# A two-layer macaron transformer on one core: every second pair's down product in the first layer's FFN made of three fp32r products

## The chip, the cores and the metric

One core of a Trainium2 chip runs the whole program. The metric is the device time of one execution in microseconds. The engines named below are TensorE (PE; PEld are its weight loads), the vector engine (DVE), ScalarE (ACT), GpSimd (POOL) and SyncE (SP), which issues most transfers.

## The reference

The input X holds 32 x 256 tokens of 128 values. Six blocks follow each other, each on a layer norm of X and added to X. The change touches the first and the third of them, which are the same mixture of experts with the same weights:

```python
x = x + 0.5 * L0_ffn(layernorm(x));  x = x + L0_attn(layernorm(x));  x = x + 0.5 * L0_ffn(layernorm(x))
x = x + 0.5 * L1_ffn(layernorm(x));  x = x + L1_attn(layernorm(x));  x = x + 0.5 * L1_ffn(layernorm(x))

def L0_ffn(x):          # 32 routed experts (inner width 64) and 8 that pass x through
    scores = softmax(x @ classifier_weight.T)
    topk_idx = top_k(scores + bias, 6);  w_full = scores at topk_idx, times 2.5, else 0
    out = x * w_full[:, 32:].sum(-1)
    for Wgu, Wd, we in experts:
        gate, up = split(x @ Wgu.T, 2)
        out = out + we[:, None] * (silu(gate) * up @ Wd.T)
```

All experts are computed for all tokens, in fp32; a token's weight for an expert it did not choose is 0.

## The kernel before

`prologue` loads the weights and turns them on TensorE. The gate and up weights are kept as two fp32r parts, high and low (`K.wg`, `K.wu`); the down weights are kept whole, in fp32 (`K.wd`, one 128x128 block for each pair of experts). Its last part on the vector engine prepares weights of the second layer (`b_part`), which SyncE stores in 24 transfers, and takes the statistics of X; a barrier ends the stage.

`l0_ffn` is called twice, as `f1` and `f2`. A call goes over 16 tiles of 512 tokens (`N`), and in a tile over 16 pairs of experts. One pair fills the 128 partitions: 64 inner values of each of two experts. Activations lie transposed, with the 512 tokens along the free dimension, so each product below is 128x128 weights by 128x512. For pair p:

- TensorE makes the gate product into `pg`, then the up product into `pu`. Each is three fp32r products (L385 to L387): high weights by high x, high by low, low by high. Each has two buffers, so gate p waits for silu p-2, and up p for gated p-2.
- ScalarE makes `silu` from `pg` (L452).
- The vector engine makes `gated` = silu x `pu` (L478) and, one step of its loop later, `hid` = gated x `wide` (L486), where `wide` holds the routing weights of the two experts, broadcast by SyncE's transfers.
- TensorE adds the down product of `hid` into `po` (L436). It is one product in fp32; the trace records two matmuls for it. It is issued LAG = 2 pairs later, behind up p+2. `hid` has HB = 4 buffers.

The order is written out by hand for each engine, in a loop over p in which each tile t also carries work of its neighbours. The transposes of the next tile's x go with p = 1, its logits with p = 3, the transposes of the last tile's output with p = 5, and those of the routing weights with p = 12. The vector engine has `norm` of the next tile at p = 0, `center` at 4, `finish` (of the last tile) at 6, `write` and `softmax` at 7, `new_stats` at 8, `topk` at 9, `strike` at 10, `zero_weight` at 12 and `zero_experts` at 14. ScalarE has the exp of the routing at p = 5, which needs another function table than silu, and the copy of the last tile's `po` into `outT` (L447) at p = 2, after the last down product of that tile. After tile 15 the loop is run once more with the rest of that tile only.

Of the kernel before, what the change touches and what calls it, by code (L numbers as in the profile page):

```python
# [5 lines left out]
F32 = mybir.dt.float32  # L6
# [8 lines left out]
P = 128  # L15
D = 128
# [133 lines left out]
class FfnWeights:  # L150


    def __init__(self, nc, K, c, cls_w, down):
        ET, H = cls_w.shape
        ER, _, I = down.shape
        pairs = ER // 2
        sb = lambda nm, s, dt=F32: c.enter_context(nc.sbuf_tensor(nm, s, dt))
        K.ER, K.ET, K.I, K.pairs = ER, ET, I, pairs
        K.wg = [sb(f"wg{k}", [P, ER, I], F32R) for k in "hl"]
        K.wu = [sb(f"wu{k}", [P, ER, I], F32R) for k in "hl"]  # L160
        K.wd = sb("wd", [P, pairs, D])
        K.wc = sb("wc", [P, ET])
        K.bias = sb("cls_bias", [P, ET])


def prologue(nc, K, T, W):
# [10 lines left out]
    with ExitStack() as c:  # L177
# [8 lines left out]
        per = K.tiles // loads  # L186
        s = c.enter_context(semaphores(nc, "load", [
            "ones_set", "ident_set", "identb_set", "gu_loaded", "d_loaded", "c_loaded", "b_loaded", "turned", "high_ready", "copied",
            "moe_loaded", "cut", "earlier_set", "pad_set", "spare_set", "part_ready", "rows_placed"]
            + [f"x_loaded{i}" for i in range(loads)]))  # L190
        block = c.enter_context(nc.Block())
        jobs = ER // 4 + pairs // 4 + 1
# [91 lines left out]
        @block.vector  # L284
        def _(v):
            v.memset(W.ones[:], 1.0)
            v.memset(W.ones3[:], 1.0)
            v.memset(W.ones8[:], 1.0)
            for j in range(jobs - 1):
                v.wait_ge(s["high_ready"], j + 1)  # L290
                if j < ER // 4:
                    for (to, frm), (high, _) in zip(places(1, j), places(0, j)):
                        m = v.tensor_tensor(to, frm, high.bitcast(F32), ALU.subtract)
                    m.then_inc(s["copied"], 1)
            v.wait_ge(s["turned"], jobs)
            v.tensor_copy(K.wc[:], ps[(jobs - 1) % 2][:, 0, 0:ET]).then_inc(s["copied"], 1)
            v.wait_ge(s["moe_loaded"], MOE_LOADS)
            for i in range(3):
                src = b_raw if i == 0 else b_rest
                v.tensor_copy(b_part[i][:], src[:]).then_inc(s["part_ready"], 1)  # L300
                v.wait_ge(s["part_ready"], i + 1)
                if i < 2:
                    v.tensor_tensor(b_rest[:], src[:], b_part[i][:], ALU.subtract).then_inc(s["cut"], 1)
                    v.wait_ge(s["cut"], i + 1)
            v.tensor_copy(W.rs[:], rs_one[:].to_broadcast([E, P]))
            v.tensor_scalar(W.n2g[:], W.n2g[:], 0.5, None, ALU.mult)
            v.tensor_scalar(W.n2b[:], W.n2b[:], 0.5, None, ALU.mult)
            for i in range(loads):
                v.wait_ge(s[f"x_loaded{i}"], 16)
                for t in range(i * per, (i + 1) * per):  # L310
                    v.bn_stats(K.stats[:, t, :], K.X[:, t, :])


def l0_ffn(nc, K, name):
# [3 lines left out]
    N = G * P  # L318
    n = K.tiles // G
    TOPK, SCALE = 6, 2.5  # L320
    HB, LAG = 4, 2
    WIDE = 4
    TURN_W = 12
    PAD = 8 - TOPK
    with ExitStack() as c:
# [14 lines left out]
        silu = [sb(f"silu{i}", [P, N]) for i in range(2)]  # L340
        gated = [sb(f"gated{i}", [P, N]) for i in range(2)]
        hid = [sb(f"hid{i}", [P, N]) for i in range(HB)]
        outT, y, ysum = sb("outT", [P, N]), sb("y", [P, G, D]), sb("ysum", [P, G, D])
        pg = [ps(f"pg{i}", [P, N]) for i in range(2)]
        pu = [ps(f"pu{i}", [P, N]) for i in range(2)]
# [1 line left out]
        s = c.enter_context(semaphores(nc, name, (  # L347
            "pad_set", "xn_ready", "xn_turned", "xT_ready", "logits_done", "logits_read", "exp_done", "w_ready", "zero_ready",
            "w_turned", "wT_ready", "w_stored", "gate_done", "up_done", "silu_done", "gated_done", "hid_done",
            "xTl_ready", "down_done",  # L350
            "outT_ready", "out_turned", "y_ready", "out_read", "route_chain", "out_chain", "turn",
            *(f"wide_loaded{i}" for i in range(WIDE)))))
        block = c.enter_context(nc.Block())
# [28 lines left out]
        def _(pe):  # L382
# [6 lines left out]
            def body(t, par, prev, cur, nxt):  # L389
                for p in range(pairs):  # L390
                    if cur:
                        k = t * pairs + p
                        b = p % 2
                        x = (xTh[par], xTl[par])
                        pair = slice(2 * p, 2 * p + 2)
                        if p == 0:
                            pe.wait_ge(s["xTl_ready"], t + 1)
                        after(pe, s["silu_done"], k - 1)
                        product(pg[b][:], [w[:, pair, :] for w in K.wg], x).then_inc(s["gate_done"], 1)
                        after(pe, s["gated_done"], k - 1)  # L400
                        product(pu[b][:], [w[:, pair, :] for w in K.wu], x).then_inc(s["up_done"], 1)
                        if p >= LAG:
                            if p == LAG:
                                after(pe, s["outT_ready"], t)
                            down(t, p - LAG)
                    if prev and p < LAG:
                        down(t - 1, pairs - LAG + p)
                    if nxt and p == 1:
                        pe.wait_ge(s["xn_ready"], t + 2)
                        after(pe, s["out_read"], t - 1)  # L410
                        for j in range(G):
                            m = pe.transpose(pm[:, j * P:(j + 1) * P], xn[1 - par][:, j, :], K.ident[:])
                        m.then_inc(s["xn_turned"], 1)
# [19 lines left out]
            def down(t, p):  # L433
                k = t * pairs + p
                pe.wait_ge(s["hid_done"], k + 1)
                pe.matmul(po[:], K.wd[:, p, :], hid[p % HB][:], start=(p == 0), stop=(p == pairs - 1)).then_inc(s["down_done"], 1)  # L436

            slots(pe, n, body)

        @block.scalar  # L440
        def _(act):
            def body(t, par, prev, cur, nxt):
                for p in range(pairs):
                    if prev and p == LAG:
                        act.wait_ge(s["down_done"], t * pairs)
                        after(act, s["out_turned"], t - 1)
                        act.copy(outT[:], po[:]).then_inc(s["outT_ready"], 1)  # L447
                    if cur:
                        k = t * pairs + p
                        act.wait_ge(s["gate_done"], k + 1)  # L450
                        after(act, s["gated_done"], k - 1)
                        act.activation(silu[p % 2][:], pg[p % 2][:], ACT.Silu).then_inc(s["silu_done"], 1)  # L452
                    if nxt and p == 2:
                        act.wait_ge(s["xn_turned"], t + 2)
                        act.copy(xTh[1 - par][:], pm[:])
# [11 lines left out]
        def _(v):  # L467
# [12 lines left out]
            def weigh(t, p):  # L480
# [3 lines left out]
                v.wait_ge(s[f"wide_loaded{p % WIDE}"], 32 * (t * (pairs // WIDE) + p // WIDE + 1))  # L484
                after(v, s["down_done"], k - HB + 1)
                v.tensor_tensor(hid[p % HB][:], gated[p % 2][:], wide[p % WIDE][:], ALU.mult).then_inc(s["hid_done"], 1)  # L486

            def zero_experts(t, par):

# [67 lines left out]
            def body(t, par, prev, cur, nxt):  # L557
                for p in range(pairs):
                    if cur:
                        if p >= 1:  # L560
                            weigh(t, p - 1)
                        gate(t, p)
                    if nxt and p == 0:
                        norm(t + 1, 1 - par)
                    if nxt and p == 4:
# [1289 lines left out]
```

## Time and profile before

| what | us |
|---|---|
| median of 3 runs | 4224.56 (4223.21 to 4228.11) |
| the profiled execution | 4227.21 |
| its span | 4225.5 |
| prologue and first norm, to the first gate product | 0 to 65 |
| first call of `l0_ffn`, to its last copy of `po` | 65 to 677 |
| second call, to its last copy of `po` | 866 to 1476 |
| PE busy | 3403.3 (81%) |
| DVE busy | 3079.4 (73%) |
| ACT busy | 1801.1 (43%) |

Busy time is the union of an engine's instructions. A matmul's end is modelled, and successive matmuls overlap in the records: a product of 512 columns is recorded as about 0.39 us while the next starts 0.23 us after it. So for TensorE the starts are read, not the durations. Where an engine sat idle ahead of an instruction, the row has the idle time and what ended it in brackets.

### The profile page before, as it was taken

Reading aid. Unit: us, or ns where it says so; the run is one execution under the profiler, and the core shown is the slowest. Engines: PE = TensorE matmul, PEld = TensorE weight load, DVE = VectorE, ACT = ScalarE, POOL = GpSimd, SP = SyncE. Lnnn points to the kernel's source line nnn. Section 1 sums busy time; section 2 is a strip of 40 time slices with the busy share of each in tenths; the row PEclk is TensorE's granted clock in tenths of the full one; section 3 lists DMA queues with packets and bytes.
Section 4 is the critical chain, followed back from the end, with each engine's and each line's share of the span. In section 5 each row is a group of like instructions: output and inputs, shape, how many; then the busy total and the mean of one; then the engine's idle time right before and its main releaser. Section 6 shows DMA issues by size and latency. Waiting matters only on the chain. (4 is left out here: it accounts for less than half of the span.)

```text
span 4225.5 us, 68270 instructions
## 1 busy us (share of the span) xinstructions
PE 3403.3 (81%) x18859; PEld 2407.4 (57%) x18859; DVE 3079.4 (73%) x8379; ACT 1801.1 (43%) x3493; POOL 783.2 (19%) x1386
## 2 busy tenths in 40 slices
PE   5999998989999968888888467166588898895590
PEld 3666665556666646666666445144366666665360
DVE  5777776667777768888886645799688888786367
ACT  2333333533333335555555344211255555554362
POOL 0000000000000023222321534000222222223450
PEclk8999998999999979999999578588799999995695
DMA  4333331033333300000000121000000000001212
GB/s 126 110 113 114 111 110 42 0 97 109 111 113 114 103 4 1 0 0 0 0 0 1 55 61 59 28 0 0 4 1 0 0 0 0 0 1 46 59 54 80
DMA packets 155523, 193.20 MB, mean 46 GB/s; under 512 B 27178, under 2 KB 81138, under 8 KB 155378
## 3 DMA queue, kind: packets, MB, share of 16 engines
q1 hardware_dynamic: 144034, 170.96, 13.3%
q0 software_dynamic: 9216, 19.19, 1.3%
q10 hardware_dynamic: 2128, 1.37, 0.1%
q8 instruction: 60, 0.98, 0.1%
q14 instruction: 85, 0.70, 0.1%
HBM read 165.40 MB, written 26.00 MB: 45 GB/s over the span
## 5 line engine op out<-in xcount | busy, mean ns | idle before, releaser
L452 ACT ACTIVATE silu_f<-pg_f 128x512 f32<-128x512 f32 x512 | 306.4, 598 | 727.2 <-PE pg_f L387 726.6
L478 DVE TENSOR_TENSOR gated_f<-silu_f,pu_f 128x512 f32<-128x512 f32 x512 | 350.4, 684 | 278.5 <-PE pu_f L387 198.1
L436 PE MATMUL po_f<-hid_f,wd 128*128 128x512 f32 x1024 | 523.5, 593 | 1.0 <-DVE hid_f L486 0.8
L1305 DVE TENSOR_REDUCE nmax_g1a<-p_g1a 128x2 f32<-128x512 f32 x512 | 349.4, 683 | 113.1 <-PE p_g1a L1037 108.7
L1305 DVE TENSOR_REDUCE nmax_g2a<-p_g2a 128x2 f32<-128x512 f32 x512 | 349.2, 683 | 112.6 <-PE p_g2a L1037 108.2
L486 DVE TENSOR_TENSOR hid_f<-gated_f,wide_f 128x512 f32<-128x512 f32 x512 | 354.4, 692 | 42.3 <-DVE biased_f L535 7.7
L385 PE MATMUL pg_f<-xTh_f,wgh 128*128 128x512 f32 x512 | 367.8, 718 | 0.0
L1204 ACT ACTIVATE probs_g2a<-p_g2a 128x512 f32<-128x512 f32 x512 | 293.0, 596 | 130.8 <-PE p_g2a L1053 130.2
L1204 ACT ACTIVATE probs_g1a<-p_g1a 128x512 f32<-128x512 f32 x512 | 293.0, 596 | 129.7 <-PE p_g1a L1053 129.1
L1009 POOL CAST keysD_g1a<-kw_g1a 32x256 fp32r<-32x256 f32 x512 | 214.0, 418 | 577.3 <-DVE kw_g1a L1264 554.9
L1009 POOL CAST keysD_g2a<-kw_g2a 32x256 fp32r<-32x256 f32 x512 | 214.0, 418 | 576.5 <-DVE kw_g2a L1264 554.1
L376 POOL TENSOR_TENSOR xTl_f<-xT_f,xTh_f 128x512 fp32r<-128x512 f32 x32 | 54.1, 1691 | 1271.9 <-ACT xT_f L456 1271.9
L1053 PE MATMUL p_g1a<-qb_g1a,keysD_g1a 128*128 128x256 f32 x1024 | 262.2, 338 | 0.8 <-ACT probs_g1a L1204 0.3
L1053 PE MATMUL p_g2a<-qb_g2a,keysD_g2a 128*128 128x256 f32 x1024 | 262.2, 338 | 0.8 <-ACT probs_g2a L1204 0.3
L436 PEld LDWEIGHTS po_f<-hid_f,wd 128*128 128x128 f32 x1024 | 187.8, 188 | 52.9 <-DVE hid_f L486 14.4
L1037 PE MATMUL p_g1a<-keysD_g1a,qa_g1a 128*128 128x512 f32 x512 | 208.0, 408 | 1.4 <-DVE nmax_g1a L1305 1.3
L1037 PE MATMUL p_g2a<-keysD_g2a,qa_g2a 128*128 128x512 f32 x512 | 208.0, 408 | 1.3 <-DVE nmax_g2a L1305 1.3
L385 PE MATMUL pu_f<-xTh_f,wuh 128*128 128x512 f32 x512 | 203.0, 397 | 0.0
L387 PE MATMUL pg_f<-xTh_f,wgl 128*128 128x512 f32 x512 | 202.7, 396 | 0.0
L387 PE MATMUL pu_f<-xTh_f,wul 128*128 128x512 f32 x512 | 201.9, 394 | 0.0
L386 PE MATMUL pu_f<-xTl_f,wuh 128*128 128x512 f32 x512 | 200.4, 391 | 0.0
L386 PE MATMUL pg_f<-xTl_f,wgh 128*128 128x512 f32 x512 | 200.1, 391 | 0.0
(540 smaller groups left out, 7644.1 us busy)
## 6 DMA issues: line engine op xcount, KB each, us to landing
wide_f<-wrow_f SPq DMA_DIRECT2D x1024, 128.0 KB, 2.9
xb_g1e<-moe_sorted SPq DMA_DIRECT2D x72, 66.0 KB, 1.9
xb_g2e<-moe_sorted SPq DMA_DIRECT2D x72, 66.0 KB, 1.8
yg_g1e<-moe_result SPq DMA_DIRECT2D x8, 512.0 KB, 4.1
yg_g2e<-moe_result SPq DMA_DIRECT2D x8, 512.0 KB, 4.1
out_dram<-X SPq DMA_DIRECT2D x1, 4096.0 KB, 15.9
wrow_f<-wT_f SPq DMA_DIRECT2D x32, 64.0 KB, 1.6
moe_result<-yb_g1e,xb_g1e POOLq DMA_INDIRECT x72, 2.2
```

The source lines that it names most:

```text
L385: pe.matmul(to, w[0], x[0][:], start=start, stop=False)
L386: pe.matmul(to, w[0], x[1][:], start=False, stop=False)
L387: return pe.matmul(to, w[1], x[0][:], start=False, stop=stop)
L436: pe.matmul(po[:], K.wd[:, p, :], hid[p % HB][:], start=(p == 0), stop=(p == pairs - 1)).then_inc(s["down_done"], 1)
L452: act.activation(silu[p % 2][:], pg[p % 2][:], ACT.Silu).then_inc(s["silu_done"], 1)
L478: v.tensor_tensor(gated[p % 2][:], silu[p % 2][:], pu[p % 2][:], ALU.mult).then_inc(s["gated_done"], 1)
L486: v.tensor_tensor(hid[p % HB][:], gated[p % 2][:], wide[p % WIDE][:], ALU.mult).then_inc(s["hid_done"], 1)
L1009: m = pool.tensor_copy(keysD[par][ROWS * i:ROWS * (i + 1), g, i, :], kw[par][ROWS * i:ROWS * (i + 1), g, :])
L1037: pe.matmul(p1[u % 2][:], qa[par][:, g, r * P:(r + 1) * P], keysD[par][:, g, 2 * pair:2 * pair + 2, :], start=True, stop=True).then_inc(s[ ...
L1053: m = pe.matmul(p2[h % 2][:, kt, :], keysD[par][:, g, i, kt * P:(kt + 1) * P], qb[par][:, g, :], start=True, stop=True)
L1204: act.activation(probs[b % PB][:], p2[b % 2][:], ACT.Exp, scale=SM).then_inc(s["exp_done"], 1)
L1305: v.tensor_reduce(nmax[:, g, r, 2 * pair:2 * pair + 2], p1[u % 2][:], AX.X, ALU.max, negate=True).then_inc(s["nmax_done"], 1)
```

## The change

The down weights of the odd pairs are also kept as a high and a low fp32r part, made in the prologue by the vector engine. For an odd pair, ScalarE casts `hid` to fp32r (`high_part`), the vector engine subtracts that from `hid` (`low_part`), and TensorE adds three fp32r products to `po` (`down_cut`). Even pairs keep the fp32 product. Down products are issued in twos at even p, for the pairs p-4 and p-3; `hid` has 8 buffers, and the copy of `po` moves to p = 3.

```diff
+        K.wd_cut = [sb(f"wd{k}", [P, pairs // 2, D], F32R) for k in "hl"]
...
+            v.tensor_copy(K.wd_cut[0][:], K.wd[:, 1::2, :]).then_inc(s["down_cut"], 1)
+            v.wait_ge(s["down_cut"], 1)
+            v.tensor_tensor(K.wd_cut[1][:], K.wd[:, 1::2, :], K.wd_cut[0][:].bitcast(F32), ALU.subtract)
             v.wait_ge(s["turned"], jobs)
...
-    HB, LAG = 4, 2
+    HB, LAG = 8, 4
...
+        hidh = [sb(f"hidh{i}", [P, N], F32R) for i in range(2)]
+        hidl = [sb(f"hidl{i}", [P, N], F32R) for i in range(2)]
...
                         product(pu[b][:], [w[:, pair, :] for w in K.wu], x).then_inc(s["up_done"], 1)
-                        if p >= LAG:
+                        if p >= LAG and p % 2 == 0:
                             if p == LAG:
                                 after(pe, s["outT_ready"], t)
                             down(t, p - LAG)
-                    if prev and p < LAG:
+                            down_cut(t, p - LAG + 1)
+                    if prev and p < LAG and p % 2 == 0:
                         down(t - 1, pairs - LAG + p)
+                        down_cut(t - 1, pairs - LAG + p + 1)
...
+            def down_cut(t, p):
+                i = p // 2
+                pe.wait_ge(s["hidl_done"], t * (pairs // 2) + i + 1)
+                product(po[:], [w[:, i, :] for w in K.wd_cut], (hidh[i % 2], hidl[i % 2]), start=False,
+                        stop=(p == pairs - 1)).then_inc(s["down_done"], 1)
...
+            def high_part(t, p):
+                i = p // 2
+                act.wait_ge(s["hid_done"], t * pairs + p + 1)
+                after(act, s["down_done"], t * pairs + p - 3)
+                act.copy(hidh[i % 2][:], hid[p % HB][:]).then_inc(s["hidh_done"], 1)
...
-                    if prev and p == LAG:
+                    if prev and p == 3:
                         act.wait_ge(s["down_done"], t * pairs)
...
                         act.activation(silu[p % 2][:], pg[p % 2][:], ACT.Silu).then_inc(s["silu_done"], 1)
+                    if cur and p % 2 == 0 and p > 0:
+                        high_part(t, p - 1)
+                    if prev and p == 0:
+                        high_part(t - 1, pairs - 1)
...
+            def low_part(t, p):
+                i = p // 2
+                v.wait_ge(s["hidh_done"], t * (pairs // 2) + i + 1)
+                after(v, s["down_done"], t * pairs + p - 3)
+                v.tensor_tensor(hidl[i % 2][:], hid[p % HB][:], hidh[i % 2][:].bitcast(F32),
+                                ALU.subtract).then_inc(s["hidl_done"], 1)
...
                         gate(t, p)
+                        if p % 2 == 1 and p > 1:
+                            low_part(t, p - 2)
+                    if prev and p == 1:
+                        low_part(t - 1, pairs - 1)
```

## Rows read from the trace of the kernel before

**Rows 1.** Busy time by stretch, one tile of the second call; us, busy (instructions).

```profile
core 0: us, PE busy (x) PEld busy (x) DVE busy (x) ACT busy (x) POOL busy (x), PEclk, DMA share, GB/s
1058.59:1074.54 15.95, 15.95 (x67) 11.05 (x66) 9.59 (x19) 8.04 (x12) 1.77 (x1) 1.00 0.35 113
1074.54:1088.41 13.87, 13.87 (x54) 9.13 (x53) 12.81 (x36) 3.59 (x6) 0.00 (x0) 1.00 0.30 92
sum 38.10, PE 38.10 PEld 25.89 DVE 28.13 ACT 14.48 POOL 1.77; mean PE 12.70 PEld 8.63 DVE 9.38 ACT 4.83 POOL 0.59
```

**Rows 2.** TensorE in order of time, pair 8: start, us, instruction.

```profile
1077.06 0.40 PE L387 MATMUL pg_f<-xTh_f,wgl 128*128 128x512 f32 x1
...
1077.76 0.39 PE L387 MATMUL pu_f<-xTh_f,wul 128*128 128x512 f32 x1
1078.00 1.02 PE L436 MATMUL po_f<-hid_f,wd 128*128 128x512 f32 x2
...
1079.31 0.39 PE L387 MATMUL pg_f<-xTh_f,wgl 128*128 128x512 f32 x1
```

**Rows 3.** ScalarE in order of time: cast of xTh, then silu 5, 6, 8, 12, 13.

```profile
1063.23 0.58 ACT L455 CAST xTh_f<-pm_f 128x512 fp32r<-128x512 f32 x1
...
1070.35 0.60 ACT L452 ACTIVATE silu_f<-pg_f 128x512 f32<-128x512 f32 x1 [1.65 <-PE pg_f L387]
1070.96 1.28 ACT L459 ACT_TABLE_LOAD   x1
...
1073.91 0.60 ACT L452 ACTIVATE silu_f<-pg_f 128x512 f32<-128x512 f32 x1
...
1077.50 0.60 ACT L452 ACTIVATE silu_f<-pg_f 128x512 f32<-128x512 f32 x1 [1.64 <-PE pg_f L387]
...
1086.52 0.60 ACT L452 ACTIVATE silu_f<-pg_f 128x512 f32<-128x512 f32 x1 [1.64 <-PE pg_f L387]
1089.19 0.60 ACT L452 ACTIVATE silu_f<-pg_f 128x512 f32<-128x512 f32 x1 [2.08 <-PE pg_f L387]
```

**Rows 4.** Vector engine in order of time, gated 6 to gated 11.

```profile
1074.54 0.69 DVE L478 TENSOR_TENSOR gated_f<-silu_f,pu_f 128x512 f32<-128x512 f32 x1 [2.02 <-ACT silu_f L452]
...
1076.47 0.68 DVE L478 TENSOR_TENSOR gated_f<-silu_f,pu_f 128x512 f32<-128x512 f32 x1
1077.07 0.68 DVE L506 SCALAR_TENSOR_TENSOR X<-ysum_f,X 128x512 f32 x1
...
1079.40 0.69 DVE L486 TENSOR_TENSOR hid_f<-gated_f,wide_f 128x512 f32<-128x512 f32 x1 [0.26 <-DVE biased_f L535]
1080.01 0.68 DVE L478 TENSOR_TENSOR gated_f<-silu_f,pu_f 128x512 f32<-128x512 f32 x1
...
1082.29 0.68 DVE L478 TENSOR_TENSOR gated_f<-silu_f,pu_f 128x512 f32<-128x512 f32 x1
...
1084.24 0.68 DVE L478 TENSOR_TENSOR gated_f<-silu_f,pu_f 128x512 f32<-128x512 f32 x1
...
1086.49 0.68 DVE L478 TENSOR_TENSOR gated_f<-silu_f,pu_f 128x512 f32<-128x512 f32 x1
```

**Rows 5.** TensorE's weight loads behind a wait for hid 7.

```profile
1080.15 0.30 PEld L436 LDWEIGHTS po_f<-hid_f,wd 128*128 128x128 f32 x2 [0.19 <-DVE hid_f L486]
...
1080.68 0.19 PEld L385 LDWEIGHTS pg_f<-xTh_f,wgh 128*128 128x128 f32 x1 [0.24 <-issue]
```

**Rows 6.** End of the second call, in order of time.

```profile
1474.19 0.69 DVE L486 TENSOR_TENSOR hid_f<-gated_f,wide_f 128x512 f32<-128x512 f32 x1
1476.10 0.58 ACT L447 COPY outT_f<-po_f 128x512 f32<-128x512 f32 x1 [2.80 <-PE po_f L436]
```

**Rows 7.** End of the prologue, in order of time.

```profile
31.67 0.34 DVE L300 CAST b_part<-b_raw 8x384 bf16<-8x384 f32 x1
32.03 15.17 SPq L208 DMA_DIRECT2D b_moe<-b_part  x24
...
49.37 0.27 DVE L102 TENSOR_TENSOR mean<-stats 128x64 f32<-128x64 f32 x1 [2.54 <-PEq L36]
```

**Rows 8.** Busy time of a stretch of attention, columns as in rows 1.

```profile
750.00:790.00 40.00, 37.02 (x199) 23.73 (x199) 28.04 (x95) 20.47 (x62) 0.00 (x0) 1.00 0.00 0
```

More of the change, by code:

```diff
@@ L188, in prologue @@
             "ones_set", "ident_set", "identb_set", "gu_loaded", "d_loaded", "c_loaded", "b_loaded", "turned", "high_ready", "copied",
-            "moe_loaded", "cut", "earlier_set", "pad_set", "spare_set", "part_ready", "rows_placed"]
+            "moe_loaded", "cut", "down_cut", "earlier_set", "pad_set", "spare_set", "part_ready", "rows_placed"]
             + [f"x_loaded{i}" for i in range(loads)]))
@@ L349, in l0_ffn @@
             "w_turned", "wT_ready", "w_stored", "gate_done", "up_done", "silu_done", "gated_done", "hid_done",
-            "xTl_ready", "down_done",
+            "xTl_ready", "down_done", "hidh_done", "hidl_done",
             "outT_ready", "out_turned", "y_ready", "out_read", "route_chain", "out_chain", "turn",
@@ L435, in down @@
                 pe.wait_ge(s["hid_done"], k + 1)
-                pe.matmul(po[:], K.wd[:, p, :], hid[p % HB][:], start=(p == 0), stop=(p == pairs - 1)).then_inc(s["down_done"], 1)
+                pe.matmul(po[:], K.wd[:, p, :], hid[p % HB][:], start=(p == 0), stop=False).then_inc(s["down_done"], 1)
+            def down_cut(t, p):
[3 more added lines that the diff above has]
+                        stop=(p == pairs - 1)).then_inc(s["down_done"], 1)
             slots(pe, n, body)
```

## The prediction

> **What bounds the kernel now.** I read the busy shares by stretch first, over one tile of the second call of `l0_ffn`, cut at three points [rows 1]. A tile is 512 tokens and 16 pairs of experts, and lasts 38.10 us. TensorE is busy in all of it, at granted clock 1.00, the upper level of 2.4 GHz. The vector engine is busy for 28.13 us of the tile, but not evenly: 60% in the first stretch, and 12.81 of 13.87 us (92%) in the second, which holds pairs 6 to 11. That unevenness is what this prediction is about.
>
> Then the instructions in order of time. On TensorE the three fp32r products of a gate take 0.70 us (start of the last gate product to start of the last up product); from the last up product of one pair to the last gate product of the next are 1.55 us, which is the fp32 down product, 0.85, and a gate, 0.70 [rows 2]. A pair is thus 0.70 + 0.70 + 0.85 = 2.24 us. ScalarE's rows give the same step: silu starts at 2.24 when only a pair lies between, at 2.67 when four transposes do (0.43 more) [rows 3]. From silu 5 to silu 13 of the tile are 18.84 us [rows 3]: eight pairs (17.9), two groups of transposes (0.86) and under 0.1 of stalls. TensorE sets the pace.
>
> The vector engine's rows show how near it is. Its order is written out: hid(p-1), gated(p), then what of routing and output falls on p. Back to back, gated to the next instruction is 0.60 (write, 1076.47 to 1077.07), hid to gated 0.61 (1079.40 to 1080.01). From gated 6 (1074.54) to gated 11 (1086.49) it never waits for TensorE: 11.95 us for five pairs, because finish, write, softmax, statistics, top-k and strike lie there [rows 4]. Gated 6 itself starts late, for silu 6 starts 3.56 us after silu 5: two table loads surround the routing exp [rows 3].
>
> **The change, part by part.**
>
> TensorE: per two pairs, the odd pair's down product becomes three fp32r products. The trace has no po product in fp32r; the nearest row is the same shape into pg, 0.70 for three, and 0.85 goes away [rows 2]. Saved: 0.16 per changed pair, 8 pairs a tile, 1.3 us; where TensorE paces, a tile takes 36.8. Bounds: 0.15 (rows as read) to 0.17 (0.23 for each product). The Trainium skill, page "FP8 and Floating Point Precision", section "TensorE Precision Notes", has true fp32 as four passes; three for four would save a quarter of 0.85, 0.21, and the total below would be some 6 us lower. These rows give 0.16, since fp32r products are 0.23 apart here.
>
> ScalarE: one cast of 128x512 per two pairs, 0.58 by the cast of xTh [rows 3], 4.7 us a tile on an engine busy for 14.5 of 38.1 [rows 1]. It stands behind an even pair's silu and waits for hid of the odd pair before. What is queued behind it is the next silu, 2.9 us later in the new order, so it hides. In the dense stretch high(7) waits for a late hid 7 and holds silu 9 back by about 2 us, but gated 9 is later than that through the vector engine's own queue: nothing.
>
> Vector engine: one low part (subtraction, 128x512, both from SBUF) per two pairs, after gated(p), p odd. Nearest rows: hid, 0.69 long and 0.61 to the next one [rows 4]. I take 0.60 per low part, as nothing of this shape follows faster; the upper bound is 0.72, an instruction and its end. On average there is room: 28.13 + 8 x 0.60 = 32.9 of 36.8. In the dense stretch there is not.
>
> Here is the sum there, with silu 5 as zero. Silu 6 starts at 3.56, gated 6 at 4.19 (0.63 later, as now) [rows 3, 4]. Gated 6 to gated 11 is 11.95 now [rows 4]; low 5 and low 7 lie in it (after gated 7 and gated 9), 1.20 more. So gated 11 starts at 4.19 + 13.15 = 17.34, low 9 at 17.94, and it ends at 18.63 (0.69). The new TensorE order puts down 8 and the three products of pair 9 behind up 12, and these wait for low 9. A wait of this kind costs 0.06 to the weight load and 0.10 more because the load is no longer hidden: hid 7 ended at 1080.09, the load of its down product started at 1080.15, and the load of the next gate 0.53 later instead of 0.43, half of 0.85 [rows 4, 5]. Pair 9's products start at 18.79. Where would TensorE be if it never waited? An odd iteration is up and the next gate, 1.39; an even one has 0.85 and 0.69 more, 2.93. Silu 5 to silu 12 is four odd ones, three even ones and one group of transposes: 5.54 + 8.79 + 0.43 = 14.76. Up 12 starts 0.20 before silu 12 (the last gate product of pair 8 starts at 1077.06 and takes 0.23 to the next, silu 8 starts at 1077.50 [rows 2, 3]); up is 0.70, down 8 is 0.85: 16.11. The stall is 18.79 - 16.11 = 2.68 us.
>
> Smaller waits ahead of it (up 10 for gated 8, about 0.8; pair 7's products for low 7, about 1.3) are inside these 2.68: the vector engine's chain runs through regardless, and TensorE only waits in other places. Deeper buffers (HB 8, LAG 4) do not help, as the vector engine issues the low part of p-3 behind gated(p-1), and TensorE asks for it one gate, one up and one fp32 down later: 0.23 + 0.70 + 0.70 + 0.85 = 2.48 after the last up product of p-1 starts. Gated, low part and semaphore take 0.60 + 0.69 + 0.06, so gated of an odd pair may start at most 1.13 after that product. Gated 8 today starts 2.25 after it (1077.76 to 1080.01) [rows 2, 4], and gated 9 is as late; it costs nothing today, where only pu and hid hang on it.
>
> After low 9 the vector engine catches up (hid 11, gated 12, hid 12, gated 13 are 0.6 to 0.9 apart against TensorE's 2.2), and the rest of the tile goes at TensorE's pace. A full tile changes by -1.3 + 2.68 = about +1.3 (39.4). There are 14 of these per call. Tile 0 has no output work of a tile before, some 2.2 us less for the vector engine there: stall 0.3, -1.0. Tile 15 has no routing and no table loads: -1.3. Per call 14 x 1.3 - 2.3 = +15.8.
>
> End of a call: now hid 15 starts at 1474.19 and the copy of po at 1476.10 [rows 6]. Then low 13 comes ahead of hid 15 (+0.5), and cast (0.58), low part (0.69) and products stand behind it, with a semaphore each: hid 15 ends 1475.36, cast to 1476.0, low to 1476.74, products to 1477.6, copy at about 1477.75: +1.6 per call. Nothing covers it.
>
> Prologue: a cast and a subtraction of 128x1024 on the vector engine, ahead of b_part. The subtraction is 1.2 (0.69 for 512 elements [rows 4] plus 0.53); the cast lies between 0.7 (the cast of 384 columns takes 0.34 [rows 7], 640 more at double the subtraction's rate 0.33) and 1.2. Together 1.9 to 2.5, taken 2.2. It is exposed: SyncE's stores of the parts start when the first one is there (32.03), run for 15.17, and the vector engine waits 2.54 for their end at 49.37 [rows 7].
>
> Sum: 2 x (15.8 + 1.6) + 2.2 = +37. The profiled execution took 4227.21, 1.71 over its span and 2.65 over the median of the runs, so it becomes 4264, and the median 4224.56 + 37 = 4262.
>
> **The rivals.**
>
> A, faster: the vector engine keeps up, and TensorE's saving stands. For it: 28 of 38 us busy [rows 1]. Against it: the dense stretch, where it would have to be 2.7 us shorter, more than all three low parts in it. 32 x 1.3 = 42 saved, less 2.2 and 3.2: 4188. The sign turns when a tile stalls less than about 1.3. Chance 0.10.
>
> B, no change: the stall is half as long, because silu 6 or the semaphore steps come sooner in the new order than in these rows. 28 x 1.3 less: 4226. Chance 0.05.
>
> C, much slower: TensorE now idles for 2.7 of 39.4 us, and if the granted clock dropped after each stall, a stretch of two pairs would cost 4.3 more, 28 times: 4380. Against it: a stretch of attention with 37.02 of 40 us busy, as idle as that, keeps 1.00 [rows 8]. The Trainium skill, "TensorE: Matmul & The Clock Gate", section "What's actually happening", makes idleness the cause of the lower clock; by rows 8 this much idleness is not enough. Chance 0.03.
>
> D, the forecast: the stall of the dense stretch outweighs the saving. 0.82.
>
> **How the numbers follow.** D alone: low part at 0.72 adds 0.12 three times in a full tile, 28 x 0.36 = 10, and the prologue 0.3: 4272. With no exposed weight load and 0.2 less in the chain, 28 x 0.4 = 11 less: 4251. My own arithmetic on unseen overlaps is good to perhaps 0.4 a tile more on either side: 4240 to 4283. The range for everything reaches from 4238 to 4284 and leaves out A, B, C, 0.18. About 0.2% (8.4 us) is what a measurement of this kernel can tell from no change. Slower 0.85 (D, C), same 0.05, faster 0.10.
>
> **What would show it.** A full tile of 39.4 us where TensorE is no longer busy throughout; TensorE's weight load of the odd pair's products waiting for hidl in iterations 10 and 12, some 1.3 and 0.5 us, and little elsewhere; even pairs' up products late by 0.8 at pair 10; the vector engine without idle time from gated 6 to low 9, 14.4 us; tile 15 at about 36.8 less its missing work; the stores of the parts starting near 34.2. I am wrong if low parts follow at well under 0.60, if TensorE waits for something in the even, sparse pairs too (then more), or if the clock falls.

## The result, and the profile after

| | before | after |
|---|---|---|
| median of 4 runs | 4224.88 us (4223.21 to 4228.11) | 4296.74 us (4290.91 to 4302.14) |
| the profiled execution, its span | 4227.21, 4225.5 | 4302.14, 4300.4 |
| first exp of the routing, call 1 and call 2 | 60.88, 861.26 | 63.06, 897.75 |
| first to last (16th) exp, call 1 and call 2 | 554.48, 553.82 | 587.44, 585.94 |

The ratio is 1.0169 [1.0151, 1.0187]: slower by 72 us. The forecast was slower by 37, with 4284 as the upper end of its range. The sign came out, the size did not. Three views of after show where to look. The first is the busy time by stretch, columns as in [rows 1]: the stretch ahead of gated 6, then gated 6 to the end of the low part of pair 9, then one whole tile.

```profile
1062.01:1077.96 15.95, 15.95 (x73) 12.09 (x72) 11.17 (x22) 9.64 (x16) 1.28 (x1) 1.00 0.35 119
1077.96:1092.49 14.53, 12.79 (x48) 8.34 (x46) 13.42 (x38) 5.00 (x9) 0.00 (x0) 1.00 0.29 88
...
1060.24:1099.76 39.52, 37.72 (x158) 27.25 (x157) 32.23 (x75) 18.73 (x31) 1.28 (x1) 1.00 0.34 108
```

Against [rows 1], TensorE is no longer busy throughout: it idles 1.80 us in the tile, 1.74 of them in the dense stretch, where the vector engine works 13.42 of 14.53 us. That is the stall of the forecast. The granted clock stays at 1.00, the 2.4 GHz level, in this tile.

The second view is the dense stretch in order of time, first on ScalarE and the vector engine, beside [rows 3] and [rows 4].

```profile
1073.77 0.60 ACT L474 ACTIVATE silu_f<-pg_f 128x512 f32<-128x512 f32 x1 [1.85 <-PE pg_f L393]
1077.33 0.60 ACT L474 ACTIVATE silu_f<-pg_f 128x512 f32<-128x512 f32 x1
1084.25 0.62 ACT L462 CAST hidh_f<-hid_f 128x512 fp32r<-128x512 f32 x1 [3.73 <-DVE hid_f L512]
...
1077.96 0.69 DVE L504 TENSOR_TENSOR gated_f<-silu_f,pu_f 128x512 f32<-128x512 f32 x1 [1.53 <-ACT silu_f L474]
1086.40 0.68 DVE L504 TENSOR_TENSOR gated_f<-silu_f,pu_f 128x512 f32<-128x512 f32 x1
1087.00 0.69 DVE L519 TENSOR_TENSOR hidl_f<-hid_f,hidh_f 128x512 fp32r<-128x512 f32 x1
1087.60 0.51 DVE L575 MAX8 top_f<-biased_f 128x8 f32<-128x42 f32 x4
1091.21 0.68 DVE L504 TENSOR_TENSOR gated_f<-silu_f,pu_f 128x512 f32<-128x512 f32 x1
1091.80 0.69 DVE L519 TENSOR_TENSOR hidl_f<-hid_f,hidh_f 128x512 fp32r<-128x512 f32 x1
```

Then TensorE in the same stretch, beside [rows 2] and [rows 5]: the two products that wait for a low part, and the up product that waits for gated 8.

```profile
1083.95 0.40 PE L393 MATMUL pg_f<-xTh_f,wgl 128*128 128x512 f32 x1
1084.87 0.50 PE L391 MATMUL pu_f<-xTh_f,wuh 128*128 128x512 f32 x1 [0.52 <-DVE gated_f L504]
1087.74 0.50 PE L391 MATMUL po_f<-hidh_f,wdh 128*128 128x512 f32 x1 [1.04 <-DVE hidl_f L519]
1092.55 0.50 PE L391 MATMUL po_f<-hidh_f,wdh 128*128 128x512 f32 x1 [0.23 <-DVE hidl_f L519]
```

With silu 5 (1073.77) as zero, silu 6 is at 3.56, gated 6 at 4.19, gated 11 at 17.44, the last low part ends at 18.72, and pair 9's products start at 18.78. The forecast had 3.56, 4.19, 17.34, 18.63 and 18.79. So this chain is not what was missed.

The third view is the vector engine and then TensorE where the loop over tiles returns. That loop takes two tiles a turn. In before the vector engine idles 0.8 us ahead of gated 0 in every tile, with or without a return, and TensorE does not wait for the norm there. The rows, all of after, are gated 15, the low part of pair 13, hid 15, and then gated 0 and the norm of the next tile.

```profile
1099.76 0.69 DVE L504 TENSOR_TENSOR gated_f<-silu_f,pu_f 128x512 f32<-128x512 f32 x1 [0.43 <-PE pu_f L393]
1100.36 0.68 DVE L519 TENSOR_TENSOR hidl_f<-hid_f,hidh_f 128x512 fp32r<-128x512 f32 x1
1100.96 0.69 DVE L512 TENSOR_TENSOR hid_f<-gated_f,wide_f 128x512 f32<-128x512 f32 x1
1104.23 0.69 DVE L504 TENSOR_TENSOR gated_f<-silu_f,pu_f 128x512 f32<-128x512 f32 x1 [2.58 <-PE pu_f L393]
1104.84 1.11 DVE L551 TENSOR_SCALAR xn_f<-X,mean,rstd 128x128 f32 x4
```

```profile
1100.63 0.39 PE L393 MATMUL pu_f<-xTh_f,wul 128*128 128x512 f32 x1
...
1106.00 0.66 PE L420 MATMUL pm_f<-ident,xn_f 128*128 128x128 f32 x4 [2.04 <-DVE xn_f L551]
```

The vector engine does nothing for 2.58 us ahead of gated 0. The row names up product 0 as what ended the wait. But the last matmul of that product starts at 1100.63 and silu 0, which takes 0.60, at 1100.45, so both had been there for over 2 us. TensorE goes on with what it has until it needs the normed x of the next tile, and stands for 2.04 us. At each of the five returns of both calls the trace shows this. From one routing exp to the next, after takes 39.2 to 39.6 on full tiles without a return and 41.4 to 43.4 on those with one: in call 1 [23.74, 36.99, 39.25, 39.32, 39.52, 41.44, 39.52, 43.24, 39.53, 41.51, 39.52, 41.38, 39.52, 43.44, 39.52]. Before has 37.58 to 38.44 for all but the first, without this alternation. The extras over the neighbours add up to 13.4 us in call 1 and 12.6 in call 2, 26 us that the forecast did not have.

The returns are not all alike. Seven of the ten lengthen their step by 1.9 to 2.4 us, and three (43.24, 43.44, and one of 43.43 in call 2) by 3.7 to 3.9. Over these three steps the granted clock is 0.96 and over the seven it is 1.00. The busy time around TensorE's wait for the norm shows the difference: first the return of the rows above, then one of the three, columns as in [rows 1].

```profile
1102.00:1106.00 4.00, 1.96 (x9) 1.27 (x8) 1.77 (x6) 0.97 (x2) 0.00 (x0) 1.00 0.34 109
1106.00:1110.00 4.00, 4.00 (x18) 3.04 (x19) 3.64 (x6) 2.15 (x5) 0.00 (x0) 1.00 0.28 81
...
1346.00:1350.00 4.00, 2.01 (x9) 1.32 (x7) 1.66 (x6) 1.02 (x2) 0.00 (x0) 1.00 0.35 103
1350.00:1354.00 4.00, 3.89 (x11) 3.08 (x12) 2.66 (x6) 1.56 (x4) 0.00 (x0) 0.57 0.23 78
```

TensorE idles 2 us in both, and behind the second the granted clock falls to 0.57 on average, near the 1.2 GHz level. So some 20 of the 26 us are the returns themselves and some 5.5 (three times 3.8 less 2.0) are this lower clock. Why it falls behind three returns and not behind the other seven, whose waits are about as long (1.6 to 2.2 us against 1.9 to 2.1), these runs do not show.

One more row of the page goes with it, the DMA queues: packets, MB, share of time. First before, then after.

```profile
q14 instruction: 85, 0.70, 0.1%
```

```profile
q14 instruction: 139, 1.14, 0.1%
```

The queue brought 54 packets more, of some 8 KB each. In the compiled program the vector engine's loop body has 299 instructions before and 349 after, those included that the profile doesn't count as busy (waits, register arithmetic, branches). 16 of the 50 added ones are the low parts of the two tiles; the rest are the waits that they bring and their registers.

### The profile page after: what moved, and what is told of

The parts are those of the page before. It is cut to its first block and busy times, and to the rows that moved or that the text cites. A ratio compares the mean times of both kernels' runs of the same rounds, so it can differ in the third digit from the quotient of the medians.

```text
span 4300.4 us, 70208 instructions
## 1 busy us (share of the span) xinstructions
PE 3398.8 (79%) x19115; PEld 2454.9 (57%) x19115; DVE 3212.7 (75%) x8637; ACT 1940.6 (45%) x3749; POOL 771.3 (18%) x1386
## 3 DMA queue, kind: packets, MB, share of 16 engines
q10 hardware_dynamic: 2128, 1.37, 0.1%
## 5 line engine op out<-in xcount | busy, mean ns | idle before, releaser
L462 ACT CAST hidh_f<-hid_f 128x512 fp32r<-128x512 f32 x256 | 158.2, 618 | 326.5 <-DVE hid_f L512 326.5
L382 POOL TENSOR_TENSOR xTl_f<-xT_f,xTh_f 128x512 fp32r<-128x512 f32 x32 | 42.2, 1318 | 1350.0 <-ACT xT_f L482 1350.0
L444 PE MATMUL po_f<-hid_f,wd 128*128 128x512 f32 x512 | 263.9, 597 | 0.0
L391 PE MATMUL pg_f<-xTh_f,wgh 128*128 128x512 f32 x512 | 213.0, 416 | 0.0
L391 PE MATMUL po_f<-hidh_f,wdh 128*128 128x512 f32 x256 | 176.7, 690 | 37.0 <-DVE hidl_f L519 36.7
```

The costliest lines, as they stand in the source:

```text
L391: pe.matmul(to, w[0], x[0][:], start=start, stop=False)
```

## The experiments

Ratios are to the kernel before. "Step" is the time from one routing exp to the next.

**Code at the loop's return, or the longer work of the tile?** Before was given more instructions on the vector engine, waits on values already reached, in sparse pairs only (body 363), with nothing else touched. And after was written out without the loop.

```diff
 # e1: gate() of before, vector engine, behind its own two waits
+                if p in (0, 1, 2, 3, 5, 13, 14, 15):
+                    for _ in range(4):
+                        v.wait_ge(s["silu_done"], k + 1)
+                        v.wait_ge(s["up_done"], k + 1)
 # e2: slots() for all engines of l0_ffn, the kernel after
-    turns = max(0, (n - ahead - PEELED) // 2)
+    turns = 0
```

> The kernel before, with 8 more waits in each gated of 8 sparse pairs a tile (0, 1, 2, 3, 5, 13, 14, 15), each for a count that is already reached: no data, no engine's work and no order changes, only the vector engine's two-tile loop grows from 299 to 363 instructions (the changed kernel has 349). Theory of code: in the changed kernel every second tile is 2 to 4 us longer than its 39.5 because the vector engine's loop code is no longer held and is fetched again at each return of the loop. Then this kernel has the same long tiles, 5 per call, 26 us in all: 4225 + 26 = 4251, and more instruction packets in the DMA table (139 in the changed kernel, 85 before). Rival: the long tiles come from the new order of data at the seam of two tiles. Then 4225, within 3, every tile 38.1.

> The changed kernel with the 16 tiles of an FFN call written out on every engine instead of looped over two at a time. Nothing is computed otherwise. Theory of code: no branch goes back, so the long tiles vanish and every full tile is 39.5: 4297 - 26 = 4271. Rival (order of data at the seam): long tiles stay, 4297. If fetching straight code itself costs, more than 4297.

Measured: e1 4249.04, 1.0054 [1.0038, 1.0071], though no work was added: steps 38.1, but 40.2 to 40.5 at each of five returns a call. Its page has the same packets as after, and TensorE's row at a return has the same wait:

```profile
q14 instruction: 138, 1.13, 0.1%
```

```profile
1071.36 0.66 PE L412 MATMUL pm_f<-ident,xn_f 128*128 128x128 f32 x4 [2.15 <-DVE xn_f L521]
```

e2 gave 4263.02, 1.0089 [1.0072, 1.0106]: every step is 39.25 to 39.3, none is longer. By ratio it is 38 us slower than before, where 37 was forecast, and 34 us faster than after. So half of the loss belongs to the loop, 26 of these 34 us to its returns.

**Is unrolling a gain by itself?** e5 is before with the same `turns = 0`.

> The kernel before with the 16 tiles of an FFN call written out instead of looped: the control to the unrolled changed kernel, which ran in 4263. Theory of code: in the kernel before the loop's return costs nothing (its tiles are all 38.1), so nothing is won: 4225, within 4. Rival: writing out wins in any kernel, by fewer register instructions on the vector engine: 4225 - 28 x 0.27 = 4217 or less, and then only the rest of the 34 us is the loop's return.

Measured: 4226.66, 0.9999 [0.9990, 1.0009], steps 38.06. Nothing is gained where the body was cheap already.

**What does the low part cost on the vector engine?** In e3 it is left out, and TensorE's second product takes the high part in its place. The three products stay three, but the result lacks the low part.

```diff
-                        if p % 2 == 1 and p > 1:
-                            low_part(t, p - 2)
-                    if prev and p == 1:
-                        low_part(t - 1, pairs - 1)
...
-                pe.wait_ge(s["hidl_done"], t * (pairs // 2) + i + 1)
+                pe.wait_ge(s["hidh_done"], t * (pairs // 2) + i + 1)
-                product(po[:], [w[:, i, :] for w in K.wd_cut], (hidh[i % 2], hidl[i % 2]), start=False,
+                product(po[:], [w[:, i, :] for w in K.wd_cut], (hidh[i % 2], hidh[i % 2]), start=False,
```

> The changed kernel without low_part: the vector engine never subtracts, and the second of the three products takes the high part of hid instead of the low one, so a part of the down product is wrong in size. TensorE and ScalarE do the same work. Theory of the dense stretch: the stall of 2.7 us in each full tile is the vector engine's three low parts on top of a stretch that was full, and the loop has 303 instructions, near the 299 of before. Then TensorE's saving stands: tiles of 36.8, and 4225 - 42 + 2.2 + about 2 = 4188. Rival: the casts of ScalarE, which wait for hid and hold the next silu back, make the stall. Then tiles stay above 38: 4225 or more.

Measured: 4195.23, 0.9931 [0.9914, 0.9947], steps 37.1 without long ones (body 303). Its trace still shows one wait a tile, that of up 10 for gated 8; between the last gate product and the up product lie 0.45 instead of 0.23. The weight load behind it then adds 0.10:

```profile
1061.45 0.40 PE L393 MATMUL pg_f<-xTh_f,wgl 128*128 128x512 f32 x1
1061.90 0.50 PE L391 MATMUL pu_f<-xTh_f,wuh 128*128 128x512 f32 x1
1062.23 0.39 PE L392 MATMUL pu_f<-xTl_f,wuh 128*128 128x512 f32 x1
```

Without these 0.3 a tile would take 36.8, the forecast's value where TensorE paces: the saving of 1.3 a tile is there. Against that 36.8, e2's 39.25 holds 2.45 of stall, of which 2.15 are the low part's by e2 less e3.

**Does moving other work out of the dense stretch help?** e4 is after with `write` at p = 13 and `new_stats` at p = 15 in place of 7 and 8.

```diff
-                    if prev and p == 7:
+                    if prev and p == 13:
                         write(t - 1)
-                    if prev and p == 8:
+                    if prev and p == 15:
                         new_stats(t - 1)
```

> The changed kernel with write of the last tile moved from p = 7 to p = 13 and new_stats from p = 8 to p = 15, on the vector engine alone; the same instructions, the same size of loop. Theory of the dense stretch: the chain from gated 6 to low 9 loses 0.8 and 1.0 us, so a full tile loses 1.8 of its stall of 2.7 and comes to 37.7: 4297 - 28 x 1.8 = 4247, the long tiles at the loop's return still there. Rival: the vector engine is late on average, not in one stretch: then nothing moves, 4297.

Measured: 4293.64, 1.0161 [1.0144, 1.0178]. This was a miss: 3 us came of it, not 50. Steps without a return are 38.8, 0.7 less than after's 39.5, where 1.8 less was forecast. Those with a return rose: two are 41.6 and 41.8, and eight are 42.9 to 43.2, with a granted clock of 0.96. The dense stretch did get shorter, for up 10 no longer waits. But the moved work lies right ahead of the next tile's norm, so the vector engine comes to that later. TensorE now waits some 0.7 for the norm in the tiles without a return, and 3.1 to 3.5 in those with one. There the idle time ahead of gated 0 is much as in after (2.67), but the lead that covered part of it is gone. First two of TensorE's rows, then the vector engine's:

```profile
1057.73 0.66 PE L420 MATMUL pm_f<-ident,xn_f 128*128 128x128 f32 x4 [0.64 <-DVE xn_f L551]
1099.29 0.66 PE L420 MATMUL pm_f<-ident,xn_f 128*128 128x128 f32 x4 [3.45 <-DVE xn_f L551]
...
1097.53 0.69 DVE L504 TENSOR_TENSOR gated_f<-silu_f,pu_f 128x512 f32<-128x512 f32 x1 [2.67 <-issue]
```

**Is GpSimd a better place for the low part?** It takes the low part off the vector engine's queue and shortens its body. e6 does this alone; e7 also drops the loop and makes the weights' parts behind the statistics of X.

```diff
 # e6: in GpSimd's body; low_part itself is unchanged but for its engine
+                    if cur and p % 2 == 0 and p > 0:
+                        low_part(t, p - 1)
+                    if prev and p == 0:
+                        low_part(t - 1, pairs - 1)
 # e7 too, in the prologue's vector engine part
                     v.bn_stats(K.stats[:, t, :], K.X[:, t, :])
+            v.tensor_copy(K.wd_cut[0][:], K.wd[:, 1::2, :]).then_inc(s["down_cut"], 1)
+            v.wait_ge(s["down_cut"], 1)
+            v.tensor_tensor(K.wd_cut[1][:], K.wd[:, 1::2, :], K.wd_cut[0][:].bitcast(F32), ALU.subtract)
```

> The changed kernel with low_part on GpSimd, in the order high_part has on ScalarE; the vector engine's queue is that of the kernel before, its loop 303 instructions. GpSimd's one subtraction of this shape takes 1.3 to 1.8 us, and the products ask for the result some 3.5 us after the cast. Theory (stall and long tiles both come from the vector engine's queue and code): as without low parts, tiles of 37.1, 4195. Rival: GpSimd's reads slow the vector engine's instructions that read twice from SBUF (hid is 1.69 us at most in the trace of before, 0.69 in the median); if each of 8 low parts a tile costs it 0.5 us or more in the dense stretch, tiles are 38 or longer and the time is 4225 or more.

> The kernel with low_part on GpSimd, the FFN written out, and the cut of the down weights moved in the prologue behind the statistics of X, where the vector engine waits for the stores of b_part. Theory: the 2.2 us of the prologue are hidden (the statistics end 2.5 us ahead of that wait's end, and 1.9 go there), the rest as the looped one: 2 us less than it, 4193. Rival: the prologue's end is not set by those stores: no difference.

Measured: e6 4250.24, 1.0055 [1.0039, 1.0072], steps 38.8; e7 4242.09, 1.0033 [1.0023, 1.0042], steps 38.46. The times of the theory, 4195 and 4193, both missed by some 50 us, and the rival came true. The groups of e6 over 150 us of the second call, the busy time and the mean ns of one being the numbers behind the bar:

```profile
L524 DVE TENSOR_TENSOR hid_f<-gated_f,wide_f 128x512 f32<-128x512 f32 x62 | 52.5, 846 | 5.7 <-DVE biased_f L573 1.0 <-DVE top_f L579 0.7 <-DVE stats L549 0.6
L383 POOL TENSOR_TENSOR hidl_f<-hid_f,hidh_f 128x512 fp32r<-128x512 f32 x31 | 42.5, 1371 | 99.8 <-ACT hidh_f L474 99.8
L555 DVE TENSOR_SCALAR xn_f<-X,mean,rstd 128x128 f32 x16 | 8.5, 594 | 0.0
```

The same groups of before:

```profile
L486 DVE TENSOR_TENSOR hid_f<-gated_f,wide_f 128x512 f32<-128x512 f32 x63 | 43.4, 690 | 5.1 <-DVE biased_f L535 1.0 <-PE po_f L436 1.0 <-DVE stats L511 0.8
L517 DVE TENSOR_SCALAR xn_f<-X,mean,rstd 128x128 f32 x14 | 3.9, 341 | 0.0
```

GpSimd takes 1371 ns where the vector engine takes 690, and the vector engine's own instructions get longer beside it: `hid` 846 instead of 690, the norm 594 instead of 341. In order of time one sees it in a single pair:

```profile
1116.62 1.29 POOL L383 TENSOR_TENSOR hidl_f<-hid_f,hidh_f 128x512 fp32r<-128x512 f32 x1 [3.50 <-ACT hidh_f L474]
1116.73 1.73 DVE L524 TENSOR_TENSOR hid_f<-gated_f,wide_f 128x512 f32<-128x512 f32 x1
```

In the full tiles of the second call TensorE waits for no low part. It waits for gated 8 (0.43) and for the norm (0.7 to 0.9), both the vector engine's work. So the low part is cheaper on GpSimd than in the vector engine's queue (38.46 or 38.8 against 39.25), but not free.

**Leave the dense pairs alone.** In e8 only pairs 1, 3, 11, 13 and 15 are cut, those whose low part does not fall between gated 6 and gated 11; the others keep the fp32 product, and have no cast and no low part either. Without the loop.

```diff
+    CUT = (1, 3, 11, 13, 15)
...
             def down_cut(t, p):
+                if p not in CUT:
+                    return down(t, p)
```

> The changed kernel, FFN written out, with pairs 5, 7 and 9 left in fp32: five cut pairs a tile (1, 3, 11, 13, 15), so no low part lies between gated 6 and gated 11 on the vector engine. Theory of the dense stretch: the stall of 2.1 us in a full tile of the unrolled changed kernel (39.25 against 37.1 without low parts) goes almost whole, and TensorE keeps five eighths of its saving of 1.0: tiles of 37.5, 4263 - 28 x 1.75 = 4214. Rival: low parts cost wherever they stand: three eighths of the loss go, tiles of 38.8, 4250.

Measured: 4215.48, 0.9972 [0.9961, 0.9984], steps 37.35, TensorE busy without a gap over 148.4 us of the second call. Five pairs at 0.16 are 0.8 a tile less than before's 38.06; measured 0.7. So the low parts of pairs 5, 7 and 9 were what TensorE waited for.

**How long may the body be?** e9 is e1 with `range(2)`: body 331, where e1 had 363. e10 is after without one wait of `low_part`, for a count that the cast of the same pair has already waited for: body 335, where after has 349.

```diff
 # e10: low_part
                 v.wait_ge(s["hidh_done"], t * (pairs // 2) + i + 1)
-                after(v, s["down_done"], t * pairs + p - 3)
```

> The kernel before with half as much added to the vector engine's loop: 4 more waits for counts already reached in each gated of 8 sparse pairs, 331 instructions in the two-tile loop (299 in the kernel before, 363 in the first experiment, 349 in the changed kernel). Theory of code with a limit by size: it shows on which side of the limit 331 lies: 4226, tiles 38.1, or about 4249, with a tile of 40.2 at each return of the loop. Rival: the cost grows with each added wait: half of 24 us, 4238.

> The changed kernel without low_part's wait for down_done, which high_part of the same pair has already waited for: the same order and the same data, 335 instructions in the vector engine's loop instead of 349. Theory of code: if 335 is below the limit the long tiles vanish and the time is 4297 - 26 = 4271, tiles 39.4; if it is above, 4297 less at most 3. Rival, that the second wait itself holds the low parts: tiles shorter than 39.5 too.

Measured: e9 4244.61, 1.0043 [1.0027, 1.006], steps 39.4 to 40.1 at the returns; packets 138 in q14. e10 4271.58, 1.0106 [1.0089, 1.0123], all steps 39.5, packets 88:

```profile
q14 instruction: 88, 0.72, 0.1%
```

One wait fewer in each low part, 14 instructions in the body, gives back 25 us. This changes the vector engine's body alone, so the price of the returns is that engine's. No step is shorter than 39.5, so it was not the wait itself that held the low parts. But 335 instructions are free here, and 331 cost 17 us over the ten returns of e9, where 363 cost 22 in e1. So the length of the body is not the whole rule. The two bodies do not start at the same place in the program, which would be a reason; no run here varies the place alone, and it stays open. e10's steps also stay 0.26 longer than e2's. Against e2, TensorE loses 0.08 and 0.18 at two of the waits for low parts; why the loop does that is open too.

**Give back the edges.** e11 is e8 with the weights' parts made behind the statistics. In e12, ScalarE also copies the next x at p = 2 ahead of the cast of `hid`, not behind it.

```diff
-                    if cur and p % 2 == 0 and p > 0:
-                        high_part(t, p - 1)
-                    if prev and p == 0:
-                        high_part(t - 1, pairs - 1)
                     if nxt and p == 2:
...
+                    if cur and p % 2 == 0 and p > 0:
+                        high_part(t, p - 1)
+                    if prev and p == 0:
+                        high_part(t - 1, pairs - 1)
```

> The kernel with pairs 5, 7 and 9 uncut (4215) and the cut of the down weights behind the statistics of X. Theory: 2.2 us less, 4213, the first norm starting at 49.3 as before. Rival: no difference.

> The same with ScalarE's order at p = 2 changed: the copies of the next tile's x ahead of the cast of pair 1. Theory: at the start of a call the cast waits for hid 1, which waits for its first transfer, and holds those copies back, so TensorE idles and its clock falls (granted 0.57 and 0.65 in the 4 us behind it): the step from the first exp of a call to the second is 25.3 and 22.5 us there against 20.9 and 21.1 before. With the swap both come to about 21: 5 us less, 4208. Rival: that step is long because down products come two pairs later: no difference.

Measured: e11 4214.79, 0.9972 [0.9962, 0.9981]; e12 4205.15, 0.9947 [0.9930, 0.9963]. e12 beats both kernels: 22 us faster than before. The first step of a call falls from 21.72 and 22.58 in e11 to 20.10 and 20.14, 4.1 us together. The medians are 9.6 apart; e11's runs scatter from 4209 to 4220, and its profiled one, 4209.00, is 3.3 over e12's. Moving the weights' parts alone shows no gain over e8 that these runs can tell, though the first norm comes at 49.68, as early as in before.

## Why the prediction was wrong in size

**The step that failed** is the sum itself: "Per call 14 x 1.3 - 2.3", which takes every full tile at the same length. It counts what the added instructions take on their engine, and holds nothing for what they do as code. At each return of the loop the vector engine stands still for 2.2 to 2.7 us ahead of gated 0, and TensorE 1.6 to 2.2 us ahead of the next transposes. The step gets 1.9 to 2.4 longer, and 3.7 to 3.9 where the clock falls as well, which makes the 26 us. The whole price of the loop, e2 against after, is 34 us: the 26, and some 0.27 on most tiles. e1 puts the cause on the length or the place of the code, as it has no other change. Without the loop (e2) the change costs 38 us for the forecast's 37, and that is partly luck: the stall is 0.23 a tile smaller than its term (6 us in all), and the start of the two calls comes out some 5 us longer than its own.

**TensorE's saving** of 1.3 a tile was right: 36.8 by e3 less its wait. A down product and a cut one in a row, from the first row to the next gate, take 1.56, where the forecast's 0.85 and 0.69 make 1.54:

```profile
1100.86 1.02 PE L444 MATMUL po_f<-hid_f,wd 128*128 128x512 f32 x2
1101.32 0.80 PE L391 MATMUL po_f<-hidh_f,wdh 128*128 128x512 f32 x1
...
1102.42 0.39 PE L391 MATMUL pg_f<-xTh_f,wgh 128*128 128x512 f32 x1
```

**The stall of the dense stretch** was right in its place, its cause and nearly its size: 2.45 for 2.68. A low part follows in 0.60 and is followed in 0.60 (1086.40, 1087.00, 1087.60), the value taken. The parts of the stall were said to be 0.8 at up 10, 1.3 at pair 7's products and 0.5 at pair 9's. In after the idle times of the rows are 0.52, 1.04 and 0.23. They count from the modelled end of the product before, some 0.16 behind the start that a next product would have had, so by starts the delays are 0.69 (1084.87 less 1083.95 less 0.23), 1.21 and 0.39. With an exposed weight load of 0.10 each, that is 0.8, 1.3 and 0.5. In e2 the second is smaller:

```profile
1071.57 0.50 PE L391 MATMUL po_f<-hidh_f,wdh 128*128 128x512 f32 x1 [0.88 <-DVE hidl_f L519]
```

A full tile is 39.25 in e2, for 39.4. Rival A is out, as e3 shows what it would have been; B too, as the stall is not half as long. C is out where it was put: no dense stretch lowers the clock, which is 1.00 over every full tile without a return. But the clock does fall behind three of the ten returns, at 1.8 us each where C had 4.3 in each of 28 tiles.

**ScalarE's cast** was costed at nothing. In a full tile that held: the late casts (1084.25 above) have the next silu right behind them, and gated waits for neither. At a call's start it did not hold. `hid` 1 is late there because it waits for the first transfers of the routing weights, the cast waits for it, and the copies of the next x stand behind the cast. First ScalarE and the vector engine, then TensorE:

```profile
76.78 0.62 ACT L462 CAST hidh_f<-hid_f 128x512 fp32r<-128x512 f32 x1 [2.64 <-DVE hid_f L512]
77.31 0.58 ACT L481 CAST xTh_f<-pm_f 128x512 fp32r<-128x512 f32 x1
...
76.06 0.69 DVE L512 TENSOR_TENSOR hid_f<-gated_f,wide_f 128x512 f32<-128x512 f32 x1 [1.23 <-DMA wide_f<-wrow_f]
```

```profile
78.42 1.09 PE L425 MATMUL pm_f<-wc,xT_f 128*128 128x40 f32 x8 [2.57 <-ACT xT_f L482]
```

The busy time around it, after and then before, columns as in [rows 1]:

```profile
76.00:80.00 4.00, 1.58 (x11) 1.49 (x12) 3.08 (x5) 2.09 (x4) 1.27 (x1) 1.00 0.65 200
80.00:84.00 4.00, 4.00 (x11) 2.44 (x10) 2.71 (x6) 1.20 (x2) 0.00 (x0) 0.57 0.47 122
```

```profile
76.00:80.00 4.00, 4.00 (x22) 3.08 (x21) 3.01 (x7) 0.70 (x2) 0.00 (x0) 1.00 0.64 197
80.00:84.00 4.00, 4.00 (x16) 2.62 (x15) 1.67 (x3) 3.94 (x5) 0.00 (x0) 1.00 0.28 102
```

The first step is 23.74 for 20.93, and 22.85 for 21.10 in the second call, the second step 0.6 shorter in each: 3.4 us in sum, where the forecast had a tile 0 that is 1.0 shorter. Part of this loss is the price of a lower clock: behind 2.4 idle us the granted clock falls to 0.57, about the 1.2 GHz level, and the same 4 us hold 11 matmuls instead of 16. The Trainium skill, page "TensorE: Matmul & The Clock Gate", section "What's actually happening", has idleness as the cause of the lower clock, and at this place the trace agrees, while the dense stretch, with 12.79 of 14.53 us busy, keeps 1.00. e12 takes this wait away, and its first steps are shorter than before's.

**The end of a call** was put at +1.6 beyond the tiles. From the last exp to the last copy of `po` the second call takes 63.48 (to 1547.17) for 61.02 [rows 6]: +2.5. By the forecast's terms it is 2.68 for the dense stretch in it, 1.6 for the end, and some 1.6 tiles' savings of 1.3 off: +2.2.

**The prologue** came out as costed: cast 0.69, subtraction 1.23, the stores from 34.21 and the first norm at 51.53 [rows 7], +2.16 for 2.2.

```profile
31.86 0.69 DVE L296 CAST wdh<-wd 128x1024 fp32r<-128x1024 f32 x1 [3.71 <-ACT wd L282]
32.59 1.23 DVE L298 TENSOR_TENSOR wdl<-wd,wdh 128x1024 fp32r<-128x1024 f32 x1
...
51.53 0.27 DVE L102 TENSOR_TENSOR mean<-stats 128x64 f32<-128x64 f32 x1 [2.53 <-PEq L36]
```

In e7, with the two behind the statistics, that norm is at 49.28: they fit beside the stores' 15.17 us.

## What to carry to other kernels

Average room (28 of 38 us) says nothing when one engine's order is fixed: add the new instructions where that order is fullest, follow them to the product that waits, and then cut only the pairs that have room. Count added waits and register work as code too, and look at the first instruction behind a loop's return: if all its inputs have long been there, the loop's body is the suspect, and writing the loop out is the test. A wait that is new in an engine's queue is to be checked at the start and the end of a stage as well, where what it waits for can be late for other reasons.

## What the runs showed of the hardware

- A longer body of the vector engine's loop cost 2.1 to 2.4 us a return in e1, 1.3 to 2.0 in e9 and 1.9 to 2.4 in after, there 3.7 to 3.9 where TensorE's clock fell behind it. Written out, after had none of it, and 299 and 303 instructions had none in the loop. The Trainium skill, page "Runtime: NRT & Kernel Launch", section "Instruction fetch mechanics", says that a taken branch to code outside the two blocks held must fetch it before execution goes on. The 53 to 54 more packets of q14 in after, e1 and e9, and their absence in e10 (88), agree with that; that 331 costs and 335 does not shows that more than the length counts.
- TensorE's granted clock behind a wait: 1.74 idle us spread over a dense stretch of 14.53 left it at 1.00. Of ten single waits of 1.6 to 2.2 us at the loop's returns seven left it at 1.00, and behind three it fell (0.57 over the 4 us of the row at 1350.00), which cost 1.8 us each.
- GpSimd beside the vector engine: a subtraction of 128x512 from SBUF took 1.37 us there, and made the vector engine's product of the same shape 0.85 on average for 0.69, up to 1.73.
- Three fp32r products of 128x512 took 0.69 to 0.70, one fp32 product 0.85: the split saves 0.16 in TensorE, against a cast of 0.62 and a subtraction of 0.69 on two other engines.
